# Mixture-of-experts results on Trainium2: scattered into one table per choice instead of gathered at the end

## The chip, the cores and the metric

The kernel runs on one core of one Trainium2 chip, in one launch. The metric is the time of that core in microseconds (us), a median of three runs. Engines are called as the profile calls them: PE (TensorE), DVE (VectorE), ACT (ScalarE), POOL (GpSimd), SP (SyncE, which only issues DMAs here). ACTq and SPq in the rows are the DMA queues of ACT and SP.

## The reference

The input x has 8 rows of 512 tokens with 128 channels, all float32. Four layers follow each other, each on a layer norm of x and added to x: a retention attention with 16 heads, an MLP of 16 blocks of which each token uses 4, a latent attention with 16 heads, and a mixture of 8 experts. The change touches the last one alone:

```python
logits = xf @ gate_w.T                      # xf: 4096 tokens x 128
probs = softmax(logits)
top_p, top_i = top_k(probs, 2)
w = top_p / (sum(top_p) + 1e-09)
capacity = int(1.25 * 4096 / 8)             # 640
oh = one_hot(top_i, 8)
rank = cumsum(oh, axis=0) - 1               # one count per choice k and expert e
keep = sum(rank * oh, axis=-1) < capacity
comb = einsum('tk,tke->te', w * keep, oh)
for e in range(8):
    y = silu(xf @ gate_proj_w[e].T) * (xf @ up_proj_w[e].T) @ down_proj_w[e].T
    out = out + comb[:, e:e + 1] * y
```

So a token has up to two expert results, one of its first and one of its second choice, and each is multiplied by its weight.

## The kernel before

**The passes.** The first three layers and the routing run as a pipeline over the 8 rows b. `stage_order` (line 94) is one list of stages, each with an offset that says which row it works on: in pass n the stages marked NEXT work on row n, FRONT on n − 1 and so on up to TAIL on n − 3 (`rows_of`, line 149, and `run_pass`, line 365). Every engine walks the same list and does its own part of each stage. Passes 0 to 2 are written out, 3 to 7 are a loop, 8 to 10 are written out again and have fewer and fewer stages.

**The routing of a row** is the stage "route" at the end of a pass. DVE computes, in a chain of linked steps (`route_rows`, line 1239; `link` waits for each result), the weights `ew` and for each of 512 x 2 choices a slot: queue (choice k, expert e) x 640 + rank, or a number past the end if the capacity is used up. Slots go to `put_at`; slots and weights also go to `route`, which SP copies into `route_all` (`keep_route`, line 442). POOL (`route_rows`, line 515) waits for that and issues eight indirect DMAs (line 523), one for each choice and 128 tokens, which scatter the normed tokens `xn3` into the table `queue_x` in DRAM: 16 queues of 640 rows of 128 words. Then it waits until they have landed and raises `fence_g` (line 529), since `xn3` is also the buffer `o_tm` into which DVE's stage "sums" of the next row writes (line 1202). In the repeated passes POOL's next job, `q_dec` (line 512), comes behind this wait; PE needs it at line 757.

**The experts.** There are 16 queues n, one for each choice and expert, first choices first. For each, SP loads rows and weights two buffers ahead (`load_queue`, line 460), PE transposes the rows (965), DVE copies them out of PSUM (1292), PE multiplies by the gate and up weights (975, 976), ACT applies Silu (689), DVE multiplies (1301), PE multiplies by the down weights (987). ACT evicts the result in one piece of 128x640 (679) and stores it to the table `queue_y` (681), in the order of the queue. PE's order is that of `pe_pair` (992), where the down product of a queue runs between the gate and up products of the next.

**The end.** After queue 7's results are stored, POOL gathers every token's first-choice result out of `queue_y` (548), 32 indirect DMAs for 8 rows x 4 tiles of 128 tokens; after queue 15's the 32 of the second choice. SP loads `x_mid`, the value of x before this layer, into `x_sum` in one DMA of 2 MB (483). DVE adds weight x result to it, one 128x128 tile at a time (1320), first all of the first choice, then the second in three groups of rows (`LAST_ROWS`), and SP stores each group's rows as they are summed (487).

**The start.** Constants are loaded by SP and ACT (428, 430, 557), ACT's first copy loads its function table behind them, and between passes 0 and 1 ACT zeroes `queue_x` with ten DMAs of 512 KB (663).

## Time and profile before

| | |
|---|---|
| time, median of 3 runs (lowest, highest) | 965.16 us (964.37, 965.71) |
| time of the profiled execution | 967.68 us |
| its span | 965.9 us |
| granted TensorE clock, mean over the span | 0.837 of full speed |
| busy: PE, DVE, ACT, POOL | 721.1, 555.7, 352.2, 191.3 us |
| bytes moved by DMA | 41.91 MB |

The span runs from the first to the last record of the profiled execution. Its own time is 1.8 us longer, which is what lies around it. An engine's busy time counts its operations, not what it waits for; for POOL an indirect DMA counts as an operation, since POOL writes its descriptors. A busy PE says little about the end of the kernel, where PE has no work at all: the share of time in a stage, and who waits for whom in it, has to be read from the timeline of that stage.

### The profile page before, as it was taken

To read this page: it belongs to the slowest core of one execution; us is meant where nothing else is said; L and a number is where in the kernel's file an instruction comes from. 1 tells how busy PE (TensorE), PEld (TensorE's weight loads), DVE (VectorE), ACT (ScalarE), POOL (GpSimd) and SP (SyncE) were. 2 spreads that over 40 slices of the span, in tenths; PEclk is the share of its full clock that TensorE was granted. 3 is DMA by queue.
4 is the path that set the end of the run, shared out by engine and by line. 5 is a ranking of instruction groups with operands and counts; after the bars stand their busy time and mean duration, and the time that the engine had idled before them with its cause. 6 is when DMAs were issued, how large, how long until landed. Compare 5 with 4: busy or idle time off the path is not lost.

```text
span 965.9 us, 17005 instructions
## 1 busy us (share of the span) xinstructions
PE 721.1 (75%) x5748; PEld 441.5 (46%) x5748; DVE 555.7 (58%) x1867; ACT 352.2 (36%) x479; POOL 191.3 (20%) x175
## 2 busy tenths in 40 slices
PE   3667698789869878978887898697686268988700
PEld 2344354545444545545454544444433247766600
DVE  4646656775777667776866777756434423333423
ACT  3013455246235514633551563463342023222200
POOL 4000100010401211040122104014004110037175
PEclk9869779959986996997799799888657579999955
DMA  4500000000000000000000000000000123455514
GB/s 119 217 12 2 11 1 1 12 12 2 22 22 0 11 22 11 0 22 11 11 8 17 18 0 23 12 1 21 14 1 24 51 74 126 128 152 182 191 47 128
DMA packets 33382, 41.91 MB, mean 43 GB/s; under 512 B 7472, under 2 KB 23601, under 8 KB 33216
## 3 DMA queue, kind: packets, MB, share of 16 engines
q1 hardware_dynamic: 22592, 21.51, 7.4%
q10 hardware_dynamic: 6656, 11.55, 3.3%
q0 software_dynamic: 4096, 8.35, 2.6%
q8 instruction: 23, 0.38, 0.2%
q14 instruction: 15, 0.12, 0.0%
HBM read 22.50 MB, written 18.87 MB: 43 GB/s over the span
## 4 chain that ended last, share of the span: by engine, by line
issue 48%; PE 30%; POOL 7%; DVE 7%; ACT 3%; DMA 3%; ACTq 1%; POOLq 0%; DVEq 0%
PE ps L859 5%; PE ps L975 4%; POOL queue_x L523 4%; PE ps L987 4%; PE ps L976 4%; POOL y_got L548 2%; PE ps L709 2%; PE ps L885 2%; DMA queue_x<-xn,put_at 2%; PE ps L796 2%; DVE probs L1103 1%; ACTq L557 1%; PE ps L818 1%; PE ps L739 1%; DVE pt L1292 1%
## 5 line engine op out<-in xcount | busy, mean ns | idle before, releaser
L630 ACT ACTIVATE pt<-ps 128x2048 f32<-128x2048 f32 x80 | 150.2, 1878 | 157.5 <-PE ps L859 157.5
L859 PE MATMUL ps<-qkaT 12*128 12x128 f32 (+3 forms) x1024 | 124.6, 602 | 34.3 <-issue 13.2
L885 PE MATMUL ps<-pt,vv 128*32 128x128 f32 (+3 forms) x1024 | 96.9, 502 | 0.5 <-DVE pt L1198 0.5
L1197 DVE SCALAR_TENSOR_TENSOR pt<-pt,causal 128x1024 f32<-128x1024 f32 (+1 forms) x80 | 84.0, 1050 | 20.5 <-ACT pt L630 19.8
L1103 DVE TENSOR_TENSOR probs<-ps,decay 128x2048 f32<-128x2048 f32 x32 | 73.3, 2291 | 30.8 <-PE ps L739 30.8
L507 POOL TENSOR_TENSOR xr<-xr,b 128x512 f32<-128x512 f32 x8 | 31.0, 3879 | 299.7 <-DVE xn L1076 299.7
L859 PEld LDWEIGHTS ps<-qkaT 12*128 12x128 f32 x1024 | 52.3, 245 | 69.5 <-issue 47.5
L1301 DVE TENSOR_TENSOR pt<-pt,ps 128x320 f32<-128x320 f32 x64 | 31.2, 487 | 83.6 <-ACT pt L689 83.6
L523 POOL DMA_INDIRECT queue_x<-xn,put_at x64 | 74.5, 1164 | 21.6 <-issue 21.6
L1198 DVE TENSOR_SCALAR pt<-pt 128x1024 f32<-128x1024 f32 (+1 forms) x80 | 63.3, 791 | 0.0
L709 PE MATMUL ps<-ident,xn 128*128 128x128 f32 x160 | 31.1, 329 | 41.5 <-DVE xn L1076 27.6
L561 ACT ACTIVATE qkaT<-ps 128x512 f32<-128x512 f32 x64 | 35.9, 596 | 68.8 <-PE ps L709 68.8
L975 PE MATMUL ps<-pt 128*128 128x320 f32 x128 | 47.7, 455 | 16.5 <-DVE pt L1292 11.9
L689 ACT ACTIVATE pt<-ps 128x320 f32<-128x320 f32 x64 | 28.0, 437 | 85.0 <-PE ps L976 83.1
L519 POOL TENSOR_TENSOR pool_one<-pool_one 1x1 f32<-1x1 f32 x8 | 1.5, 183 | 258.9 <-DVE route L1268 258.9
L885 PEld LDWEIGHTS ps<-pt,vv 128*32 128x32 f32 x1024 | 27.1, 116 | 50.1 <-issue 41.8
L548 POOL DMA_INDIRECT qkaT<-queue_y,get_at x32 | 31.9, 998 | 88.0 <-DMA queue_y<-pt 78.5
L976 PE MATMUL ps<-pt 128*128 128x320 f32 x128 | 46.0, 442 | 0.0
L739 PE MATMUL ps<-q_lanes,kT 32*128 32x512 f32 x256 | 37.6, 657 | 11.2 <-DVE probs L1103 10.0
L987 PEld LDWEIGHTS ps<-pt 128*128 128x128 f32 x320 | 40.5, 192 | 5.8 <-issue 1.1
L709 PEld LDWEIGHTS ps<-ident,xn 128*128 128x128 f32 x160 | 22.8, 170 | 44.4 <-issue 42.6
L987 PE MATMUL ps<-pt 128*128 128x128 f32 x320 | 40.8, 275 | 0.9 <-ACT pt L679 0.9
(177 smaller groups left out, 1217.2 us busy)
## 6 DMA issues: line engine op xcount, KB each, us to landing
queue_x<-pt ACTq DMA_DIRECT2D x10, 512.0 KB, 4.9
pt<-queue_x SPq DMA_DIRECT2D x16, 320.0 KB, 3.5
queue_y<-pt ACTq DMA_DIRECT2D x16, 320.0 KB, 3.9
x_in<-in_x SPq DMA_DIRECT2D x8, 256.0 KB, 2.8
x_mid<-xb SPq DMA_DIRECT2D x8, 256.0 KB, 2.0
pt<-in_w_eg SPq DMA_DIRECT2D x16, 128.0 KB
pt<-in_w_eu SPq DMA_DIRECT2D x16, 128.0 KB
pt<-in_w_ed SPq DMA_DIRECT2D x16, 128.0 KB, 2.0
```

The source lines that it names most:

```text
L523: pool.indirect_dma_start(queue_x[:, :], bass.IndirectOffsetOnAxis(ap=put_at[:, j, k:k + 1], axis=0), xn3[:, j, :], None, bounds_check=SLO ...
L548: pool.indirect_dma_start(y_got[k][:, b, tile_of(j)], None, queue_y[0:NE * CAP * (k + 1), :], bass.IndirectOffsetOnAxis(ap=get_at[:, b, 2 ...
L630: S.activation(pt[:, n % SLOTS_PT, :, :].rearrange("p g c -> p (g c)"), quad, ACT.Exp, scale=QK_SCALE)\
L709: m = PE.transpose(bank(name)[:, tile_of(j)], src(j), ident[:])
L859: m = PE.matmul(ps[:, 4 + g, col:col + T - t0], kaT[r, k, tile_of(c)], qaT[r, k, t0:T], start=True, stop=True)
L885: m = PE.matmul(acc[32 * g:32 * g + 32, t0:T], vv[:, c, u, g, lane_of, :], p[:, g, col:col + T - t0], start=start, stop=stop)
L975: PE.matmul(gu_ps[:, t % 2, 0:HALF], wg[:, w, tile_of(mm)], x_half, start=True, stop=True)
L976: PE.matmul(gu_ps[:, t % 2, 512:512 + HALF], wu[:, w, tile_of(mm)], x_half, start=True, stop=True).then_inc(gu_full, 1)
L987: m = PE.matmul(y_ps[:, tile_of(j)], act_h[:, w, mm, tile_of(j)], wd[:, w, mm, :], start=(mm == 0), stop=(mm == 1))
L1103: V.tensor_tensor(probs[:, c % 2, :, :].rearrange("p h t -> p (h t)"), quad, decay[:].rearrange("p h t -> p (h t)"), ALU.mult).then_inc(qu ...
L1197: V.scalar_tensor_tensor(out=own, in0=own, scalar=P_LO, in1=mask, op0=ALU.max, op1=ALU.min)
L1198: V.tensor_scalar(rest, rest, P_LO, P_HI, ALU.max, ALU.min).then_inc(pt_ready, 1)
```

## The change

Each row that is scattered into `queue_x` is three words longer: 128 values, the two weights of the token (times keep), and the token's row number, which POOL advances by 512 for every row b (`row_id`). So a queue carries with it where each result belongs and by what it is multiplied. In the expert stage DVE copies row numbers and weights of a queue out of `xq` (two copies of 128x5); ACT evicts the result in five pieces of 128x128, each scaled by its weights, into one of four buffers; and POOL scatters it with five indirect DMAs into `y_rows[k]`, one table in DRAM for each choice with one row per token. Unused slots carry row number 32768, past the end, which the scatter leaves out. Both tables are zeroed at the start by SP, for tokens without a result.

At the end the tables are read by plain DMAs, the first in one of 2 MB, the second in eight of 256 KB issued by SP and ACT in turn, and DVE adds them without a weight, 128x512 at a time. The store of `queue_y`, the copy `route_all`, all gathers and their index computation are gone. The loops of ACT and DVE over the queues are written out. The core of the diff:

```diff
+XW = D + TOPE + 1
+PUT = 16 * CT
+YBUF = 4
+ZEROS = SLOTS // 1024 + TOPE * B * T // 1024
...
-        queue_x = dram("queue_x", [SLOTS, D])
-        queue_y = dram("queue_y", [SLOTS, D])
+        queue_x = dram("queue_x", [SLOTS, XW])
+        y_rows = [dram(f"y_rows{k}", [B * T, D]) for k in range(TOPE)]
...
-        xn3 = sb("xn3", [TOK, NT, D])
+        xn3 = sb("xn3", [TOK, NT, XW])
...
+        row_id = xn3[:, :, XW - 1].bitcast(u32)
+        to_row, of_row = sb("to_row", [TOK, NQ, CT], u32), sb("of_row", [TOK, NQ, CT])
...
-                      (causal[:], io["c_causal"]), (queue_of[:], io["c_queue"]), (wo[:], io["wo"]),
+                      (causal[:], io["c_causal"]), (queue_of[:], io["c_queue"]), (tok[:], io["c_tok"]), (wo[:], io["wo"]),
...
@@ SP
+            sp.wait_ge(zeros_ready, 2)
+            for y in y_rows:
+                for z in range(B * T // 1024):
+                    sp.dma_start(y[1024 * z:1024 * z + 1024, :].rearrange("(p r) c -> p (r c)", r=8),
+                                 late[:, 8 * XW:8 * XW + 1024]).then_inc(queue_zeroed, 16)
...
-            def keep_route(b):
-                sp.wait_ge(route_ready, b + 1)
-                sp.dma_start(route_all[:, b, :], route[:].rearrange("p a c -> p (a c)")).then_inc(route_kept, 16)
...
+                else:
+                    sp.wait_ge(x3_kept, 16 * (B + 1))
+                    sp.dma_start(x_sum, x_mid.rearrange("b p c -> p b c")).then_inc(x_back, 16)
                 with sp.Fori(NE // 2 * k + (k == 0), NE // 2 * (k + 1)) as i:
                     for w in range(2):
                         load_queue(i, w, k)
...
+            for q in range(YBUF):
+                sp.wait_ge(y_put[q], PUT * NE // YBUF)
+            sp.dma_start(y_got[0], y_rows[0].rearrange("(b p j) c -> p b (j c)", b=B, p=TOK)).then_inc(y0_back, 16)
+            for b in range(0, B, 2):
+                for q in range(YBUF):
+                    sp.wait_ge(y_put[q], PUT * NQ // YBUF)
+                sp.dma_start(y_got[1][:, b, :], y_of_row[1][b]).then_inc(y1_back[b], 16)
+            for b in range(0, B, 2):
+                sp.wait_ge(summed, b + 1)
+                sp.dma_start(out_rows[b], x_sum[:, b, :].rearrange("p (j c) -> p j c", j=NT)).then_inc(out_done, 16)
...
@@ POOL
-                pool.wait_ge(fence_g, 2 * b + 1)
+                pool.wait_ge(fence_g, 3 * b + 1)
                 pool.wait_ge(route_ready, b + 1)
+                G.tensor_tensor(row_id, row_id, row_step[:, 0:NT], ALU.add).then_inc(fence_g, 1)
+                pool.wait_ge(fence_g, 3 * b + 2)
                 G.tensor_tensor(pool_one[:], pool_one[:], pool_one[:], ALU.add).then_inc(fence_g, 1)
...
+            def put_rows(n):
+                pool.wait_ge(y_ready, n + 1)
+                for j in range(CT):
+                    pool.indirect_dma_start(y_rows[n // NE][:, :],
+                                            bass.IndirectOffsetOnAxis(ap=to_row[:, n, j:j + 1], axis=0),
+                                            yq[:, n % YBUF, j, :], None, bounds_check=B * T - 1, oob_is_err=False)\
+                        .then_inc(y_put[n % YBUF], 16)
...
@@ ACT
+            def keep_results(n):
+                after(act, y_put[n % YBUF], PUT * (n // YBUF))
                 act.wait_ge(queue_done, n + 3)
+                act.wait_ge(row_of_ready, n + 1)
+                for j in range(CT):
+                    ins = S.activation(yq[:, n % YBUF, j, :], y_ps[:, tile_of(j)], ACT.Copy, scale=of_row[:, n, j:j + 1])
+                ins.then_inc(y_ready, 1)
...
@@ DVE
-                v.wait_ge(route_kept, 16 * (b + 1))
...
-                link(V.tensor_tensor(slot_g, slot[:], keep[:], ALU.mult))
-                link(V.scalar_tensor_tensor(out=slot[:], in0=keep[:], scalar=-PAST_END, in1=slot_g,
-                                            op0=ALU.mult, op1=ALU.add))
+                link(V.scalar_tensor_tensor(out=slot[:], in0=slot[:], scalar=-PAST_END, in1=keep[:],
+                                            op0=ALU.add, op1=ALU.mult))
                 V.tensor_scalar(put_at[:], slot[:], PAST_END, None, ALU.add)
-                V.tensor_tensor(weight, ew[:], keep[:], ALU.mult).then_inc(route_ready, 1)
+                V.tensor_tensor(xn3[:, :, D:D + TOPE], ew[:], keep[:], ALU.mult).then_inc(route_ready, 1)
...
                 V.tensor_copy(xqT[:, w, :], xqT_psum[:, 0:CAP]).then_inc(xqT_ready, 1)
+                V.tensor_copy(to_row[:, n, :], xq[:, w, :, XW - 1].bitcast(u32))
+                V.tensor_copy(of_row[:, n, :], xq[:, w, :, D + k]).then_inc(row_of_ready, 1)
...
+            v.wait_ge(y0_back, 16)
+            for b in range(B):
+                V.tensor_tensor(x_sum[:, b, :], x_sum[:, b, :], y_got[0][:, b, :], ALU.add).then_inc(first_summed, 1)
+
+            for b in range(B):
+                v.wait_ge(first_summed, b + 1)
+                v.wait_ge(y1_back[b], 16)
+                V.tensor_tensor(x_sum[:, b, :], x_sum[:, b, :], y_got[1][:, b, :], ALU.add).then_inc(summed, 1)
```

Two places where instructions stand in another order. The first is SP at the end of the expert stage: before, the last loads of the loop, the load of `x_sum` and the stores.

```order
L468 DMA pt<-in_w_ed 128x256
L478 REGISTER_ALU
L478 COMPARE_AND_BRANCH
L483 DMA probs<-x_mid 128x8x512
L487 DMA out<-probs 128x4x128 x8
L190 UNCONDITIONAL_BRANCH
```

Now the load of `x_sum` stands between SP's two loops over queues, that is ahead of the rows of queue 8 (`pt<-queue_x`, which is `xq`) and the weights behind them:

```order
L476 DMA pt<-in_w_ed 128x256
L489 REGISTER_ALU
L489 COMPARE_AND_BRANCH
L488 DMA probs<-x_mid 128x8x512
L489 UNCONDITIONAL_BRANCH
L489 ISA
L471 ISA
L471 DMA pt<-queue_x 128x655
```

The one load has moved up by the 8 queues of the second loop, and everything that SP issues for queue 8 is behind it in the same DMA queue.

The second place is POOL in the repeated passes. Before, a route was one small operation, eight scatters, one small operation, and then the next pass's `q_dec`:

```order
L517 ISA
L518 REGISTER_ALU
L519 TENSOR_TENSOR pool_one<-pool_one 1x1
L523 DMA queue_x<-xn,put_at 10240x128 x8
L526 REGISTER_ALU
L527 REGISTER_ALU
L529 TENSOR_TENSOR pool_one<-pool_one 1x1
L536 REGISTER_ALU
L536 COMPARE_AND_BRANCH
L512 TENSOR_TENSOR q_dec<-qT,qdecay 128x512
```

Now it is:

```order
L539 ISA
L540 REGISTER_ALU
L541 TENSOR_TENSOR xn<-xn,row_step 128x4
L542 REGISTER_ALU
L543 TENSOR_TENSOR pool_one<-pool_one 1x1
L547 DMA queue_x<-xn,put_at 10240x131 x8
L550 REGISTER_ALU
L551 REGISTER_ALU
L553 TENSOR_TENSOR pool_one<-pool_one 1x1
L560 REGISTER_ALU
L560 COMPARE_AND_BRANCH
```

One operation on 128x4 and a wait for it came in ahead of the scatters, and each of the eight scatters carries 131 words a row instead of 128.

## Rows read from the trace of the kernel before

**Rows 1.** The page of the profile, its first line

```profile
span 965.9 us, 17005 instructions
```

**Rows 2.** Timeline of ACT, 895 to 966 us: start us, us, engine, line, operation, out<-in, count [idle before]

```profile
903.18 0.70 ACT L679 ACTIVATE pt<-ps 128x640 f32<-128x640 f32 x1 [0.45 <-PE ps L987]
...
906.00 0.44 ACT L689 ACTIVATE pt<-ps 128x320 f32<-128x320 f32 x1 [2.12 <-PE ps L976]
...
911.47 0.70 ACT L679 ACTIVATE pt<-ps 128x640 f32<-128x640 f32 x1 [0.45 <-PE ps L987]
...
914.84 0.70 ACT L679 ACTIVATE pt<-ps 128x640 f32<-128x640 f32 x1 [2.67 <-PE ps L987]
```

**Rows 3.** Timeline of POOL, 895 to 966 us: the first and the last of 32 gathers

```profile
918.57 0.99 POOL L548 DMA_INDIRECT y_got<-queue_y,get_at  x1 [19.60 <-DMA queue_y<-pt]
...
959.03 1.00 POOL L548 DMA_INDIRECT y_got<-queue_y,get_at  x1 [0.30 <-issue]
```

**Rows 4.** Line 757 on PE, why it sat idle: releaser: us in all, times

```profile
  POOL q_dec L512: 11.9, 5
```

**Rows 5.** Timeline of POOL, 225 to 262 us, the end of a route in a repeated pass

```profile
252.03 0.97 POOL L523 DMA_INDIRECT queue_x<-xn,put_at  x1 [0.30 <-issue]
254.41 0.18 POOL L529 TENSOR_TENSOR pool_one<-pool_one 1x1 f32<-1x1 f32 x1 [1.40 <-DMA queue_x<-xn,put_at]
254.73 1.26 POOL L512 TENSOR_TENSOR q_dec<-qT,qdecay 128x512 f32<-128x512 f32 x1
```

**Rows 6.** Timeline of DVE, 722 to 796 us, first step of the last row's sums

```profile
746.81 0.36 DVE L1205 RECIPROCAL den_r<-ps 128x32 f32<-128x32 f32 x1 [8.27 <-POOL pool_one L529]
```

**Rows 7.** Timeline of ACT, 0 to 130 us

```profile
12.98 0.45 ACTq L557 DMA_DIRECT2D w_gate<-in_w_gate  x1
...
13.47 1.28 ACT L561 ACT_TABLE_LOAD   x1 [13.47 <-issue]
...
20.83 0.81 ACT L596 ACTIVATE v_lanes<-ps 128x128 f32<-128x128 f32 x4
...
23.63 10.44 ACTq L663 DMA_DIRECT2D queue_x<-pt  x9
...
45.89 0.78 ACT L602 ACTIVATE retT<-ps,gbias,gscale 128x512 f32<-128x512 f32 x1 [22.05 <-DVE gbias L1137]
```

**Rows 8.** Timeline of POOL, 722 to 796 us, first scatter of route 6

```profile
733.51 1.82 POOL L523 DMA_INDIRECT queue_x<-xn,put_at  x1 [0.57 <-issue]
```

**Rows 9.** DMA issues by line: count, KB each, median us from issue to landing

```profile
pt<-queue_x SPq DMA_DIRECT2D x16, 320.0 KB, 3.5
...
probs<-x_mid SPq DMA_DIRECT2D x1, 2048.0 KB, 9.5
...
out<-probs SPq DMA_DIRECT2D x8, 256.0 KB, 2.9
...
queue_x<-xn,put_at POOLq DMA_INDIRECT x64, 2.2
```

**Rows 10.** Timeline of SP, 895 to 966 us: the load of x_sum

```profile
903.66 0.40 SPq L483 DMA_DIRECT2D probs<-x_mid  x1
```

**Rows 11.** Timeline of DVE, 895 to 966 us: the 32 sums of the first choice

```profile
913.57 9.87 DVE L1320 SCALAR_TENSOR_TENSOR probs<-qkaT,route_all,probs  x32 [2.04 <-DMA probs<-x_mid]
```

**Rows 12.** The page, costliest groups: busy us, mean ns | idle before

```profile
L1103 DVE TENSOR_TENSOR probs<-ps,decay 128x2048 f32<-128x2048 f32 x32 | 73.3, 2291 | 30.8 <-PE ps L739 30.8
```

**Rows 13.** Windows: A:B, us, busy of each engine (count), PEclk, DMA share, GB/s

```profile
29.00:32.00 3.00, 3.00 (x42) 1.95 (x38) 2.29 (x1) 0.00 (x0) 0.00 (x0) 0.53 1.02 404
...
948.00:950.00 2.00, 0.00 (x0) 0.00 (x0) 0.00 (x0) 0.00 (x0) 1.39 (x3) 0.50 1.05 296
```

**Rows 14.** Chain of waits, 722 to 796 us: one linked step of the route

```profile
766.20 0.18 DVE slot L1265
```

**Rows 15.** Timeline of SP, 826 to 850 us: the load of queue 8's rows

```profile
837.71 0.34 SPq L463 DMA_DIRECT2D pt<-queue_x  x1
```

**Rows 16.** Timeline of PE, 834 to 850 us: the transposes of queue 8

```profile
844.59 0.71 PE L965 MATMUL ps<-ident,pt 128*128 128x128 f32 x5
```

173 lines of the change are left out of this document (68 added, 105 removed).

## Prediction

> **What bounds the kernel now.** The profiled execution has a span of 965.9 us [rows 1] and a time of 967.68 us; the median of the three runs shown is 965.16 us, 2.5 us less. I work out the change of the span and take it from both. What a measurement of this kernel can tell from no change is about 0.2%, 1.9 us.
>
> I read the end first, since the change replaces it. ACT's last two evictions of expert results start at 911.47 and 914.84 us [rows 2]. After them POOL issues 32 gathers, from 918.57 to 959.03 us [rows 3]: 40.46 us over 31 steps, 1.305 us each. So the last 50.4 us of the span (965.9 − 915.5) are ruled by POOL's issue of one choice's gathers; the DMA engines are nearly idle, and VectorE's sums wait. Then I read the expert stage: its period is about 8.3 us for each of the 16 queues (evictions at 903.18 and 911.47 us [rows 2]), and ACT waits for TensorE in it. Last I read the eight route steps in front of it. In the repeated passes TensorE waits for POOL's q_dec, 11.9 us in 5 waits [rows 4], and q_dec stands behind the eight scatters of a route and their landing [rows 5]; in the last passes VectorE waits 8.27 us for the same chain [rows 6]. So what a route step costs on POOL counts fully.
>
> **The end, −23.7 us.** *POOL.* It now issues five scatters per queue, 5 × 1.3 = 6.5 us, under the period of 8.3, so it keeps up through the stage. But the last two results come only 3.4 us apart [rows 2], so its last ten scatters run as one block. ACT evicts in five pieces instead of one: one piece was 0.70 us [rows 2], four pieces of 128x128 took 0.81 us [rows 7], so I take 1.1 us and y_ready of queue 14 comes at 912.6 us. With about 0.75 us from signal to scatter (0.57 us of it are seen as the idle time ahead of a first scatter [rows 8], 0.14 us lie between two steps of POOL [rows 5]) the ten start at 913.35; the last starts 9 × 1.3 later, at 925.05, and lands 2.2 us on [rows 9], at 927.3 us. Queue 15's own results are ready by 916 us: it is the queue on POOL that decides here, not TensorE.
>
> *Loads, sums, output.* Both x_sum and the first table are in by then: the 2 MB load of 903.66 us [rows 10] is now the first table's; the one of before landed in time for sums at 913.57 us [rows 11], and the eight first sums end by about 919. The second table is 8 loads of 256 KB, four on each queue, 8 sums and 8 stores. A sum of 128x512 is 0.57 us by a quarter of a larger one of 2.291 us [rows 12], and 1.23 us by four of the 32 sums of 9.87/32 us each [rows 11]; I take 0.66, near the row of its own operation. If only latency counts: 2.9 us for the first load, as for a store of its size [rows 9], 8 × 0.66 us, 0.4 us of issue [rows 10], 2.9 us to landing: 927.3 + 11.5 = 938.8 us. If the DMA engines are full: 2.1 MB of loads at 404 GB/s and 2.1 MB of stores in 512-byte pieces at 296 GB/s, both seen at a share above 1.0 [rows 13], are 5.2 + 7.1 = 12.3 us; a store's 2.9 us leave 2.0 beyond its moving (256 KB at 296 GB/s is 0.9), and issuing the first loads takes 0.6: 942.2 us. Loads and stores overlap and the engines have work throughout, so I take the second, 942.2 against 965.9: **−23.7 us**. Ends: −27.1 (latency only), and −20.8 (all 4.2 MB at the stores' rate, 14.2 us, and 1 us of waits: 945.1).
>
> **Route steps, +1.0 us.** VectorE loses one linked step, 0.20 us with its gap (0.18 busy) [rows 14]. POOL gets row_id + step on 128x4 ahead of its fence: its smallest operation is 0.18 us and the next follows 0.14 us after [rows 5], so +0.32 (nobody's cover: the scatters stand behind it). The eight scatters carry 131 words instead of 128: nothing of that length is in the trace. If POOL's time goes by rows, its 0.97 us stays [rows 5]; if the landing grows by the bytes, 2.2 us [rows 9] grows by 2%. I take +0.1 us on each wait that ends in a landing, hardly more than the bytes ask. That is −0.20 + 0.32 + 0.1 = +0.22 per step if VectorE's gain counts fully, and seven steps have someone waiting for all of it (5 waits of TensorE, 2 of VectorE); the wait for the route's copy, which also goes, gives a little back. So +1.5 less some 0.5: **+1.0**, with ends −1.6 (only VectorE's 8 × 0.20 counts) and +4 (0.5 us for each of 8). The Trainium skill (DMA: Bandwidth & Descriptors, How a descriptor splits into AXI transactions) says that a piece which does not begin at a multiple of 256 bytes costs more transactions than its length asks, which speaks against rows of 524 bytes. By it, eight rows on each engine, up to 8 beats more each at the page's 32 bytes and 27 GiB/s per engine, an estimate of 0.07 us on each scatter's landing, the term would be 1.5 instead of 1.0 us and the time 945.5.
>
> **Start, +0.5 us.** One constant more is issued on ACT, ahead of its table load. Issues follow each other by 0.49 us (12.98 to 13.47) [rows 7], and the first copy, which TensorE waits for, stands right behind the table load: **+0.5**. POOL's new memsets wait for the constants: the last is issued at 13.5 us, lands by 16.5 at the 2.9 us of a 256 KB store [rows 9], and they take 1 to 2.5 us (q_dec, 512 words a partition with two inputs, takes 1.26 [rows 5]); TensorE, ACT and VectorE wait for them only ahead of work at 23 us or so. The zeroing grows from 5.2 to 9.6 MB, on two queues: at 404 GB/s [rows 13] 24 us from about 18, over by 42 us. ACT's issues of it from 23.63 took 10.44 us (9 of the 10) and could take twice that; its next work starts at 45.89 us, 22.05 us after the one before [rows 7]. I cost it at nothing; at 296 GB/s [rows 13] it would be over by 50 us and hold ACT for 4.
>
> **The load of x_sum, +2.0 us.** It moves from the end of SP's list to ahead of queue 8's rows, on the same queue. That queue's load was issued at 837.71 us [rows 15] and its transposes started at 844.59 [rows 16]: 6.9 us of cover, of which the load needs 3.5 [rows 9]. Now 2 MB stand in front, 5.2 us at 404 GB/s [rows 13], with one issue of 0.4 us more. 0.4 + 5.2 + 3.5 = 9.1, less 6.9: 2.2 us, and the two weight loads behind have about the same. TensorE has no slack to give it back: **+2.0**, ends 0 and +4 (the 2 MB load took 9.5 us in all [rows 9]).
>
> **Nothing**: ACT's five pieces take 0.4 us more than the one, and behind the one ACT idles 2.12 us until TensorE's next products [rows 2]; without this cover it is 16 × 0.4 = 6 us. VectorE's two copies of 128x5 stand behind the copy that TensorE waits for and ahead of work that waits for ACT. The stores of results and of the route by the hardware queues go, and were waited for by POOL alone. Sum: −23.7 + 1.0 + 0.5 + 2.0 = −20.2: span 945.7, profiled time 947.5, median **945.0 us**.
>
> **Rivals.** *(A) As worked out*, 945 us, 940 to 950 by itself.
> *(B) The rows of 131 words cost POOL more; slower than before.* If POOL has to write two pieces for a row over 512 bytes, each scatter of a route grows by up to its own 0.97 us. Seven routes wait for all eight and the last for four: 60 × 0.97 = 58 us, 1003 us. It decides from 20.2/60 = 0.34 us per scatter. For it: no scatter of that length was seen, and these chains are the waited-for ones [rows 4, 6]. Against: gathers into SBUF and scatters out of it cost the same 0.97 to 1.0 us [rows 3, 5], which looks like a price per row.
> *(C) The long straight-line code of ACT and VectorE is fetched late.* 20.2/16 = 1.26 us per queue would undo the gain: 965 us. Against: 32 gathers without a loop keep their 1.305 us [rows 3].
> *(D) The sums hold POOL up.* The eight first sums of the new kernel run beside POOL's last scatters. A scatter beside VectorE's clamps took 1.82 us [rows 8] where another took 0.97 [rows 5]; two such are +1.7 us, four +3.4: 948 us. Against: the sums of before ran until 923.4 us, beside four of the 1.305 us gathers [rows 3, 11], and these kept 1.0 us. The Trainium skill (GPSIMD Engine Reference, Specifications) says that GpSimd's way to SBUF contends with VectorE instructions with two SBUF inputs. By that rule alone (D) is what happens; the gathers beside the sums disagree, so its chance stays small.
> *(E) The tail is bound by latency*, and x_sum's load finds its cover: 945.0 − 3.4 − 2.0 = 939.6 us. Against: loads and stores together ask the DMA engines for more than the 11.5 us of that path.
>
> **Numbers.** A 0.66, B 0.06, C 0.03, D 0.09, E 0.16. A, D and E are faster; of B a small half of the range near zero and of C give "same" 0.02, the rest slower 0.06. Faster 0.92. The range takes A with its bounds, D and E, and some of TensorE's clock: the granted clock moved between 0.53 and 1.0 in this kernel [rows 13], and a shift of a few waits in ten passes may land it elsewhere: 937 to 954 us.
>
> **What would show it.** Right: ten scatters in one block from 913 to 926 us plus the shifts, y1 loads right behind, DMA share near 1 for 12 us, the span's end 17 us after the last scatter's start; one wait of TensorE of 1 to 3 us on the rows of queue 8; route scatters of 0.97 us and waits of TensorE for q_dec of about 2.6 us. Wrong: scatters of a route over 1.1 us, scatters of results over 1.3 us apart, no wait at queue 8, an expert period other than 8.34 us, or TensorE held at the start by the zeroing.

## The result, and the profile after

The changed kernel takes 933.05 us (median of 4 runs, 928.74 to 943.34), the kernel before, measured beside it, 964.76 us (4 runs): a ratio of 0.967, interval [0.9604, 0.9735]. A second measurement of both gave 0.967 again [0.9635, 0.9713], and in all later ones the kernel before had medians of 963 to 967 us, with single executions from 956 to 970 us. Ratios compare the faster executions alone where those of one kernel fell into two groups, so in the table further down a median and its ratio need not fit together (978.4 us and 1.001). The forecast was 945.0 us with a range of 937 to 954: the direction was right and the size was not, by 12 us. The profiled execution took 935.02 us; its page has these lines:

```profile
span 933.2 us, 16772 instructions
...
L568 POOL DMA_INDIRECT y_rows<-pt,to_row x80 | 78.8, 985 | 75.6 <-ACT pt L702 55.8
```

The span is 32.7 us shorter than the 965.9 of [rows 1]. I cut both at three places that each kernel has: the end of the first route (POOL's last `pool_one` of row 0), that of the eighth, and the start of ACT's last eviction.

| stretch | before, us | after, us | change | forecast |
|---|---|---|---|---|
| start to the end of route 1 | 254.41 | 247.85 | −6.6 | +0.5 |
| end of route 1 to end of route 8 (at 778.87, 763.00) | 524.46 | 515.15 | −9.3 | +1.0 |
| to the start of the last eviction (914.84, 905.98) | 135.97 | 142.98 | +7.0 | +2.0 |
| from there to the span's end | 51.0 | 27.2 | −23.8 | −23.7 |

**The end** came out within 0.1 us of the forecast, in part by luck, as shown further down. The timelines of POOL, ACT, DVE and SP in the kernel after (start us, us, engine, line, operation, out<-in, count, [idle before]) answer to [rows 2, 3, 10, 11]:

```profile
904.09 0.97 POOL L568 DMA_INDIRECT y_rows<-pt,to_row  x1 [2.21 <-ACT pt L702]
905.37 1.50 POOL L568 DMA_INDIRECT y_rows<-pt,to_row  x1 [0.30 <-issue]
907.17 1.50 POOL L568 DMA_INDIRECT y_rows<-pt,to_row  x1 [0.30 <-issue]
908.97 0.97 POOL L568 DMA_INDIRECT y_rows<-pt,to_row  x1 [0.30 <-issue]
...
916.63 0.97 POOL L568 DMA_INDIRECT y_rows<-pt,to_row  x1 [0.30 <-issue]
```

```profile
901.92 1.40 ACT L702 ACTIVATE pt<-ps,of_row 128x128 f32<-128x128 f32 x5 [0.44 <-PE ps L1010]
905.98 1.40 ACT L702 ACTIVATE pt<-ps,of_row 128x128 f32<-128x128 f32 x5 [2.65 <-issue]
918.94 1.87 ACTq L717 DMA_DIRECT2D y_got<-y_rows  x4
923.82 4.53 ACTq L720 DMA_DIRECT2D out<-probs  x4
```

```profile
903.46 4.97 DVE L1329 TENSOR_TENSOR probs<-probs,qkaT 128x512 f32<-128x512 f32 x8 [1.46 <-DMA qkaT<-y_rows]
922.49 5.27 DVE L1334 TENSOR_TENSOR probs<-probs,y_got 128x512 f32<-128x512 f32 x8 [14.06 <-DMA y_got<-y_rows]
```

The windows of the same stretch (A:B, us, busy of each engine, granted clock, DMA share, GB/s) show why latency alone did not set it:

```profile
918.93:933.20 14.27, 0.00 (x0) 0.00 (x0) 5.12 (x8) 0.00 (x0) 0.00 (x0) 0.50 0.90 294
```

Ten scatters are one block of 12.5 us between the first start and the last, the loads follow 2.3 us after the last start, and then the DMA engines have a share of 0.90 for 14.3 us. The last eviction starts 4.06 us behind the one before it, where it was 3.37 us in the kernel before [rows 2]. Two scatters took 1.50 us; both lie beside the first sums of DVE (903.46 to 908.43). So does the scatter of 904.09, which kept its 0.97.

**The load of x_sum** cost more than forecast. SP's timeline, and the transposes that open queues 8 to 10 on PE (these answer to [rows 15, 16]):

```profile
821.85 0.39 SPq L488 DMA_DIRECT2D probs<-x_mid  x1
822.63 0.33 SPq L471 DMA_DIRECT2D pt<-queue_x  x1
```

```profile
820.96 0.71 PE L988 MATMUL ps<-ident,pt 128*128 128x128 f32 x5
...
832.34 1.33 PE L988 MATMUL ps<-ident,pt 128*128 128x128 f32 x5 [2.87 <-DMA pt<-queue_x]
...
843.39 0.71 PE L988 MATMUL ps<-ident,pt 128*128 128x128 f32 x5
```

The queues beside these two take 8.34 us. The one that waits takes 11.38, which is 3.0 more where 2.0 to 2.2 was forecast, and the one behind it takes 11.05 too. It doesn't wait for its rows; its five transposes take 1.33 us where they take 0.71 elsewhere, and the granted clock of 832.34 to 843.39 is 0.70. Wait and clock together are 5.75 us, not 2.0.

**The passes** are the surprise: 9.3 us shorter where the forecast had them 1.0 longer. The lengths from route end to route end are 88.6, 85.0, 85.1, 81.8, 83.2, 68.6, 32.3 us before and 84.8, 82.1, 82.0, 81.7, 83.4, 68.2, 33.0 after, so all of the gain lies in the first three. Windows of the first two passes, before:

```profile
254.41:343.04 88.63, 74.80 (x636) 42.87 (x636) 61.11 (x214) 38.67 (x49) 15.50 (x13) 0.85 0.03 12
343.04:428.02 84.98, 71.46 (x636) 41.52 (x636) 61.03 (x214) 38.56 (x49) 15.49 (x13) 0.88 0.04 12
```

and after:

```profile
247.85:332.63 84.78, 72.52 (x636) 42.80 (x636) 60.62 (x213) 38.49 (x50) 15.34 (x14) 0.86 0.04 13
332.63:414.75 82.12, 68.61 (x636) 40.22 (x636) 60.46 (x213) 38.33 (x50) 15.17 (x13) 0.92 0.04 13
```

Both have the same 636 matmuls per pass and nearly the same work on the other engines. What differs is the last column but two, the granted clock, and with it PE's busy time: 74.8 us at 0.85, 68.6 at 0.92. In a pass of 82 us the clock is 0.50 (1.2 GHz) in two stretches of 3.4 and 10.3 us, from 18 and 28 us behind the route's end; in the pass of 88.6 us it is 0.50 from 3.5 to 7 us and again for 24 us from 27 on.

The route's chain itself also got shorter, not longer. Here are DVE and POOL at the end of a route before (row 2):

```profile
412.22 0.22 DVE L1254 TENSOR_TENSOR rank_oh<-ps,oh 128x64 f32<-128x64 f32 x1
...
413.83 0.17 DVE L1267 TENSOR_SCALAR put_at<-slot 128x8 uint32<-128x8 f32 x1
...
415.80 1.21 DVE L1197 SCALAR_TENSOR_TENSOR pt<-pt,causal 128x1024 f32<-128x1024 f32 x1
...
420.23 0.44 DVE L1180 TENSOR_TENSOR rot_a<-qa_tm,cos 128x272 f32<-128x272 f32 x1 [0.46 <-ACT qa_tm L616]
```

```profile
414.88 1.02 POOL L523 DMA_INDIRECT queue_x<-xn,put_at  x1 [0.54 <-issue]
416.20 1.67 POOL L523 DMA_INDIRECT queue_x<-xn,put_at  x1 [0.30 <-issue]
418.17 1.84 POOL L523 DMA_INDIRECT queue_x<-xn,put_at  x1 [0.30 <-issue]
420.31 1.20 POOL L523 DMA_INDIRECT queue_x<-xn,put_at  x1 [0.30 <-issue]
421.82 0.97 POOL L523 DMA_INDIRECT queue_x<-xn,put_at  x1 [0.30 <-issue]
```

and after:

```profile
399.40 0.22 DVE L1276 TENSOR_TENSOR rank_oh<-ps,oh 128x64 f32<-128x64 f32 x1
...
400.72 0.17 DVE L1285 TENSOR_SCALAR put_at<-slot 128x8 uint32<-128x8 f32 x1
...
402.68 1.22 DVE L1219 SCALAR_TENSOR_TENSOR pt<-pt,causal 128x1024 f32<-128x1024 f32 x1
```

```profile
401.05 0.20 POOL L541 TENSOR_TENSOR xn<-xn,row_step 128x4 uint32<-128x4 uint32 x1 [28.46 <-DVE xn L1286]
...
402.05 1.02 POOL L547 DMA_INDIRECT queue_x<-xn,put_at  x1 [0.55 <-issue]
403.37 1.38 POOL L547 DMA_INDIRECT queue_x<-xn,put_at  x1 [0.30 <-issue]
405.06 1.84 POOL L547 DMA_INDIRECT queue_x<-xn,put_at  x1 [0.31 <-issue]
407.20 0.97 POOL L547 DMA_INDIRECT queue_x<-xn,put_at  x1 [0.30 <-issue]
...
414.75 0.18 POOL L553 TENSOR_TENSOR pool_one<-pool_one 1x1 f32<-1x1 f32 x1 [1.48 <-DMA queue_x<-xn,put_at]
```

From rank_oh to put_at it is 1.32 us instead of 1.61: the link (0.20) and 0.09 for the wait on the route's copy, which had long landed. From put_at to the first scatter it is 1.33 instead of 1.05: row_id and its fence. But the scatters give this back. A scatter that starts while DVE multiplies by the causal mask (two inputs in SBUF) is longer by nearly what is left of that operation: that of 416.20 before, with the causal product running until 417.01, took 1.67 us instead of 0.97, and that of 403.37 after, with the product running until 403.90, took 1.38. The fourth scatter of before started 0.08 us inside rot_a and took 1.20; that of after started 0.21 us ahead of rot_a, ran beside it and kept 0.97. In all the stretch from rank_oh to the route's end is 15.80 us before and 15.35 after. The Trainium skill (GPSIMD Engine Reference, Specifications) says that GpSimd's interfaces to SBUF contend with DVE instructions of two SBUF inputs; with these rows, and with the two of 1.50 us above, the trace agrees. It doesn't happen each time: the scatter of 904.09 started within those sums too and the fourth one here just ahead of rot_a, and both took 0.97 us.

### The profile page after: what moved, and what is told of

It is laid out like the page before. It is cut to its first block and busy times, and to the rows that moved or that the text cites. A ratio compares the mean times of both kernels' runs of the same rounds, so it can differ in the third digit from the quotient of the medians.

```text
span 933.2 us, 16772 instructions
## 1 busy us (share of the span) xinstructions
PE 708.9 (76%) x5748; PEld 436.5 (47%) x5748; DVE 546.7 (59%) x1839; ACT 362.8 (39%) x543; POOL 206.3 (22%) x204
## 5 line engine op out<-in xcount | busy, mean ns | idle before, releaser
L882 PE MATMUL ps<-qkaT 12*128 12x128 f32 (+3 forms) x1024 | 119.6, 581 | 34.8 <-issue 13.5
L568 POOL DMA_INDIRECT y_rows<-pt,to_row x80 | 78.8, 985 | 75.6 <-ACT pt L702 55.8
L882 PEld LDWEIGHTS ps<-qkaT 12*128 12x128 f32 x1024 | 51.2, 240 | 69.6 <-issue 48.5
L1321 DVE TENSOR_TENSOR pt<-pt,ps 128x320 f32<-128x320 f32 x64 | 31.3, 489 | 83.2 <-ACT pt L709 83.2
L547 POOL DMA_INDIRECT queue_x<-xn,put_at x64 | 71.6, 1119 | 21.9 <-issue 21.9
L732 PE MATMUL ps<-ident,xn 128*128 128x128 f32 x160 | 31.0, 328 | 43.2 <-DVE xn L1098 27.5
L998 PE MATMUL ps<-pt 128*128 128x320 f32 x128 | 48.9, 466 | 16.9 <-DVE pt L1310 11.9
L999 PE MATMUL ps<-pt 128*128 128x320 f32 x128 | 46.7, 447 | 0.0
L762 PE MATMUL ps<-q_lanes,kT 32*128 32x512 f32 x256 | 36.5, 640 | 12.7 <-DVE probs L1125 11.5
```

Source lines behind the costliest of these rows:

```text
L547: pool.indirect_dma_start(queue_x[:, :], bass.IndirectOffsetOnAxis(ap=put_at[:, j, k:k + 1], axis=0), xn3[:, j, :], None, bounds_check=SLO ...
L568: pool.indirect_dma_start(y_rows[n // NE][:, :], bass.IndirectOffsetOnAxis(ap=to_row[:, n, j:j + 1], axis=0), yq[:, n % YBUF, j, :], None, ...
L732: m = PE.transpose(bank(name)[:, tile_of(j)], src(j), ident[:])
L882: m = PE.matmul(ps[:, 4 + g, col:col + T - t0], kaT[r, k, tile_of(c)], qaT[r, k, t0:T], start=True, stop=True)
L998: PE.matmul(gu_ps[:, t % 2, 0:HALF], wg[:, w, tile_of(mm)], x_half, start=True, stop=True)
L999: PE.matmul(gu_ps[:, t % 2, 512:512 + HALF], wu[:, w, tile_of(mm)], x_half, start=True, stop=True).then_inc(gu_full, 1)
```

## The experiments

Below, "stretch" is the time from rank_oh to the end of the route, "wait" TensorE's idle time until q_dec behind it, and "passes" the first four lengths from route end to route end, all read from the timelines of one profiled execution of each kernel; the stretch is that of row 2. "Time" is a median, and "ratio" is to the kernel before, measured beside it.

| run | stretch | wait, row 1 | passes, us | time, us | ratio |
|---|---|---|---|---|---|
| before | 15.80 | 2.53 | 88.6 85.0 85.1 81.8 | 963 to 967 | |
| before, q_dec ahead | 15.59 | none | 84.8 85.9 84.8 85.7 | 958.1 | 0.994 |
| before + early x_sum | 15.81 | 2.53 | 88.7 85.2 85.1 81.8 | 972.3 | 1.009 |
| before + wide rows | 15.88 | 2.60 | 88.7 88.7 88.7 84.5 | 974.4 | 1.015 |
| the same + row_id | 15.88 | 2.59 | 88.6 88.7 88.7 88.2 | 978.4 | 1.001 |
| before, link fewer | 15.47 | 2.20 | 84.8 82.0 82.2 84.3 | 949.7 | 0.989 |
| before, no link, no copy | 15.47 | 2.20 | 84.8 82.1 82.0 81.8 | 954.2 | 0.988 |
| after | 15.35 | 2.21 | 84.8 82.1 82.0 81.7 | 933.1 | 0.967 |
| after again | 15.36 | 2.06 | 84.6 82.1 82.0 81.6 | 929.8 | 0.967 |
| after, x_sum late, sums behind, q_dec ahead | 15.62 | none | 85.6 85.7 85.1 82.1 | 940.0 | 0.976 |
| after, x_sum late, sums behind | 15.37 | 2.20 | 82.2 84.6 82.1 81.6 | 922.5 | 0.957 |
| after, x_sum late | 15.35 | 2.06 | 84.6 82.1 82.1 81.6 | 928.1 | 0.963 |
| after, link back | 15.57 | 2.29 | 84.9 82.2 82.2 84.4 | 940.4 | 0.978 |
| after, copy back | 15.51 | 2.25 | 84.8 82.2 82.3 84.5 | 936.0 | 0.973 |
| after, two links more | 15.91 | 2.59 | 88.7 88.8 88.7 88.2 | 959.3 | 0.989 |
| after, 2 POOL steps more | 15.35 | 2.04 | 84.6 82.1 82.0 82.9 | 945.8 | 0.977 |
| after, 5 POOL steps more | 16.66 | 4.04 | 85.6 88.1 85.6 86.7 | 970.9 | 1.004 |

Three things are not in the table. The profiled execution need not be a typical one: it is the fastest of ten with 5 POOL steps more (957.96 us), the longest of ten for the kernel before with q_dec ahead (970.69), and one of the longer for wide rows with row_id (982.61). The length between the ends of routes 6 and 7 varies too: it is 63.0 to 63.2 us in four of the ten profiles of the change and its variants, 68.2 to 68.9 in the other six, and 65.0 to 68.7 in the seven with gathers at the end. The change itself shows both, 68.2 and then 63.2. And the first route ends between 246.5 and 257.1 us whatever was edited: 252.0 us in the mean of the seven profiles with gathers, 252.3 in that of the ten others. So a few us of any difference between two of these times can come from places that the four passes do not show.

**x_sum late.** The load goes back behind the last expert loads, ahead of the first table's:

```diff
-                else:
-                    sp.wait_ge(x3_kept, 16 * (B + 1))
-                    sp.dma_start(x_sum, ...)
...
+            sp.wait_ge(x3_kept, 16 * (B + 1))
+            sp.dma_start(x_sum, x_mid.rearrange("b p c -> p b c")).then_inc(x_back, 16)
             for q in range(YBUF):
                 sp.wait_ge(y_put[q], PUT * NE // YBUF)
```

> The changed kernel with the load of x_sum moved back behind the last expert loads, just ahead of the load of the first table. Theory: the wait for queue 8's rows (2.87 us of idle PE) and the half clock of the queue behind it (periods of 11.38 and 11.05 us in place of 8.34) are the price of the early load, 5.8 us; without it the 16 periods are 8.3 us each, the two 2 MB loads at the end are still in before the first sums are wanted (4.2 MB at 404 GB/s from 894 us, over by about 906), and the time falls by 5 to 6 us against the changed kernel. Rival: the wait moves: the first sums or the scatters at the end start later and give 2 us or more back, so that the gain is under 4 us.

928.12 us (922.98 to 930.87), ratio 0.9629 [0.9593, 0.9665]. No queue waits and queues 7 and 8 take 8.34 us, and the expert stage (last route's end to last eviction's start) is 137.3 us against 143.0 and 142.6 in the two profiles of the change; the end stays at 27.5. So the early load costs 5.3 to 5.7 us, and nothing at the end needed it early. The median is only 1.7 us below that of the repeated run (929.78), and the profiled execution is 1.1 us longer: its first route ended 6.2 us later (256.15 against 249.92), in code that is the same in both. So the gain is read from the stage, and the medians alone do not show it.

**Early x_sum in the kernel before.**

```diff
+                else:
+                    sp.wait_ge(x3_kept, 16 * (B + 1))
+                    sp.dma_start(x_sum, x_mid.rearrange("b p c -> p b c")).then_inc(x_back, 16)
```

> The kernel before with one edit of the change alone: the load of x_sum ahead of queue 8's rows. Theory: PE waits about 3 us for these rows, the granted clock then falls to half and the next queue takes about 2.7 us more, 5 to 6 us in all and nothing comes back at the end, where the gathers rule: 970 us where the kernel before takes 965. Rival (my prediction's term): a wait of 2 us and nothing behind it, 967 us.

972.29 us, ratio 1.009 [1.0057, 1.0123]: 0.9% slower. The two queues take 11.34 and 10.88 us, the stage 141.6 instead of 136.0, and the end is 51.1 us as before. This is the load's price alone, in the other kernel: +5.6.

**Wide rows in the kernel before.**

```diff
-        queue_x = dram("queue_x", [SLOTS, D])
+        queue_x = dram("queue_x", [SLOTS, XW])
...
-        xn3 = sb("xn3", [TOK, NT, D])
+        xn3 = sb("xn3", [TOK, NT, XW])
```

> The kernel before with rows of 131 words in xn3, queue_x and xq and nothing else (three unused words set to zero once). Theory: POOL's scatter stays at 0.97 us and its landing at 2.2 us grows by 0.1 us or so, at most +1 us over the eight routes; any larger move of the passes in either direction is where TensorE's granted clock falls, not the rows. Rival: the wider rows or the other addresses of xn3 make the passes faster by themselves, and this kernel already shows the 16 us by which the passes of the changed kernel are shorter: 949 us.

974.43 us, ratio 1.015 [1.0101, 1.02]. Scatters of 131 words take 0.97 us as those of 128 do, so rival B's price does not exist; the landing takes 1.47 instead of 1.39 us. That 0.08 us would be 0.6 us over eight routes. The rest is the passes: 88.7 three times, then 84.5, with the clock at 0.50 right behind the first three of these routes.

**The change once more**, unchanged:

> The changed kernel once more, unchanged, for the spread of its passes and of the stages behind them. If the 16 us by which its passes were shorter in the one profile come from the change, its last route ends at 763 us (within 2 us) here too, and the kernel before, run beside it, stays near 965. If they come from where the granted clock falls, the end of the last route moves by several us from run to run in both kernels, and their times overlap less than the medians say: 928 to 943 us against 958 to 966 us as seen so far.

929.78 us, 0.9674 [0.9635, 0.9713]. The first four passes repeat to 0.2 us (84.6, 82.1, 82.0, 81.6), so their lengths are mostly a property of the kernel, not of an execution; in one later profile of a variant the first two changed places (82.2, 84.6). The fifth and sixth lengths do not repeat: 82.2 and 63.2 us here, 83.4 and 68.2 in the first profile, so that the end of route 1 to that of route 8 is 508.2 us here and 515.2 there. Nor does the end of the first route (249.92 against 247.85). The −6.6 us of the first line in the table of stretches is of that kind, and I do not count it to the change.

**One link fewer in the kernel before.**

```diff
-                link(V.tensor_tensor(slot_g, slot[:], keep[:], ALU.mult))
-                link(V.scalar_tensor_tensor(out=slot[:], in0=keep[:], scalar=-PAST_END, in1=slot_g,
-                                            op0=ALU.mult, op1=ALU.add))
-                V.tensor_scalar(put_at[:], slot[:], PAST_END, None, ALU.add)
+                link(V.scalar_tensor_tensor(out=slot_p[:], in0=slot[:], scalar=-PAST_END, in1=keep[:],
+                                            op0=ALU.add, op1=ALU.mult))
+                V.tensor_scalar(put_at[:], slot_p[:], PAST_END, None, ALU.add)
+                V.tensor_tensor(slot_g, slot[:], keep[:], ALU.mult)
```

> The kernel before with VectorE's chain ahead of the scatters one linked step shorter, as in the change, and nothing else of it (narrow rows, the route's copy, the gathers at the end stay). Open: which edit makes the steady passes of the change 82 us long where those of before are 85. Theory L (the link decides): the passes between the ends of the routes of rows 1 to 5, before 88.6, 85.0, 85.1, 81.8 us, become 84.8, 82.1, 82.0, 81.7, that is 10 us in all, and the time goes from 963 to 953. Rival (the link alone is worth its 0.20 us per pass): passes of 84.8 to 88.5, the time 961 to 963.

949.74 us, 0.9885 [0.9838, 0.9933]. A step of 0.20 us eight times brings 11 us by the ratio and 14 by the medians. The first three passes are those of the change, the fourth is 84.3; the four together are 7.1 us shorter than before.

**Wide rows and row_id in the kernel before** (beside the edit above, the addition on POOL and its fence):

> The kernel before with rows of 131 words and, in each route step of POOL, the addition to the row numbers and its fence, as in the change; VectorE's chain, the route's copy and the end stay as they were. The run with wide rows alone had passes of 88.7, 88.7, 88.7, 84.5, 83.4 us. Theory P (POOL's later scatters decide where TensorE's clock falls): passes of 82 us and a time near 955. Rival (each such step costs its own 0.3 us): passes as with wide rows alone or 0.3 us longer, the time 973 to 976.

Passes of 88.6, 88.7, 88.7, 88.2 us, in an execution of 982.61 us; four of the eleven took 959.6 to 969.1 us and have no profile, so this run alone doesn't refute theory P (the one further down without link and copy does, since it has the change's passes without POOL's step). What it shows is the stretch, which is that of wide rows alone, 15.88 us: put_at to first scatter +0.28, second scatter 1.39 instead of 1.67. Within the stretch row_id costs nothing.

**The link put back in the change.**

```diff
-                link(V.scalar_tensor_tensor(out=slot[:], in0=slot[:], scalar=-PAST_END, in1=keep[:],
-                                            op0=ALU.add, op1=ALU.mult))
+                link(V.tensor_tensor(slot_g[:], slot[:], keep[:], ALU.mult))
+                link(V.scalar_tensor_tensor(out=slot[:], in0=keep[:], scalar=-PAST_END, in1=slot_g[:],
+                                            op0=ALU.mult, op1=ALU.add))
```

> The change with the one linked step of VectorE put back (slot times keep as a step of its own). Theory L: the passes go back from 84.8, 82.1, 82.0, 81.7 to 88.6, 85 us, the time from 930 to 940. Rival: passes 0.2 us longer each, the time 930 to 932.

940.40 us, 0.9778 [0.9702, 0.9854]. The time is what theory L said, the passes are not: 84.9, 82.2, 82.2, and only the fourth goes to 84.4. Of the 15 us between this profile's span (942.7) and that of the change once more (928.0), the four passes are 3.4; most of the rest is the first route's end (3.8) and the sixth length (5.4), which vary by themselves, so the agreement of the time is luck. The link alone does not make the passes of before.

**The copy and its wait put back in the change** (with a table of zeros that nothing reads):

```diff
+            def keep_route(b):
+                sp.wait_ge(route_ready, b + 1)
+                sp.dma_start(route_all[:, b, :], ...).then_inc(route_kept, 16)
...
+                v.wait_ge(route_kept, 16 * (b + 1))
```

> The change with the route's copy by SP and VectorE's wait for it put back (what is copied is a table of zeros that nothing reads). Theory C (the copy and its wait decide the place of the low clock): passes go back to 85 to 88.6 us, the time from 930 to 940. Rival (the copy had long landed, nobody waits): passes of 82 us and the time of the change within 2 us.

935.96 us (930.48 to 946.77), 0.9732 [0.9629, 0.9834]: in the four passes it does what the link does, to 0.2 us in each. Both are small delays of DVE, and the kernel before has both. That was the next theory.

**Two links more in the change** (slot times keep, twice, ahead of the step shown above):

> The change with two linked steps of VectorE more ahead of the scatters (slot times keep, twice, read by nothing). So far the stretch from rank_oh to the end of a route's scatters orders the runs: 15.35 us in the change (first passes 84.7, 82.1, 82.0, 81.7 us), 15.46 to 15.57 in the three runs between (84.8, 82.2, 82.2, 84.4), 15.80 to 15.88 in the kernel before and its two relatives with wide rows (88.6, then 85 or 88.7). Theory S (the length of that stretch decides in which of few patterns TensorE's clock falls): 15.8 us here, passes of 88.6 and 85 or more, the time from 930 to 943 or more. Rival (VectorE's steps do not matter, the route's copy and the gathers' kernel around it do): 15.8 us, passes of 82 to 84.6, the time 931 to 937.

959.33 us, 0.9894 [0.982, 0.9968]: 0.40 us more in a chain of DVE, 0.56 in the stretch, and 26 us more time, of which 24 are in the four passes. A window of its second pass:

```profile
344.63:433.41 88.78, 74.86 (x636) 42.94 (x636) 61.42 (x215) 38.67 (x49) 15.31 (x13) 0.85 0.04 12
```

This run also has the early load of x_sum. Windows of the queue that waits for it and the next, here:

```profile
853.32:864.19 10.87, 7.51 (x43) 5.81 (x42) 3.26 (x8) 4.55 (x14) 5.12 (x7) 1.00 0.84 284
864.19:872.59 8.40, 7.40 (x42) 5.89 (x43) 2.60 (x7) 1.75 (x4) 4.75 (x5) 1.00 0.34 117
```

and in the change:

```profile
820.96:832.34 11.38, 7.52 (x44) 5.81 (x42) 3.27 (x8) 4.55 (x14) 5.64 (x7) 0.99 0.87 274
832.34:843.39 11.05, 10.05 (x41) 7.52 (x42) 2.60 (x7) 1.75 (x4) 4.24 (x5) 0.70 0.25 87
```

The wait is 0.5 us shorter (PE idle 2.37 against 2.87 us), but here the clock stayed at 1.00 and the next queue took its 8.4 us. In all eight profiles with the early load TensorE waited 2.1 to 3.0 us. In six of them the clock fell and the two queues took 5.1 to 6.1 us more together; in this one and in that with five POOL steps it did not, and they took 2.6 and 2.5 us more. The length of the wait doesn't tell the two kinds apart: the clock fell behind waits of 2.06 and 2.26 us and not behind 2.27 and 2.37.

**Two POOL steps more in the change** (0.27 us each, ahead of the scatters):

```diff
                 pool.wait_ge(fence_g, 5 * b + 2)
+                G.tensor_tensor(no_step[:], no_step[:], no_step[:], ALU.add).then_inc(fence_g, 1)
+                pool.wait_ge(fence_g, 5 * b + 3)
+                G.tensor_tensor(no_step[:], no_step[:], no_step[:], ALU.add).then_inc(fence_g, 1)
+                pool.wait_ge(fence_g, 5 * b + 4)
```

> The change with two small steps more on POOL ahead of a route's scatters (0.32 us each with its fence), VectorE's chain as in the change. Theory S: the stretch is 15.35 plus 0.64 us, less what the second scatter (1.38 us beside VectorE's work) gives back, at most 0.4: 15.6 to 16.0 us, and the passes go to 84.4 us or more, from 15.8 on to 88.6; time 936 to 950. Rival (only VectorE's own timing counts): passes as in the change plus at most 0.6 us each, time 930 to 935.

945.84 us, 0.9767 [0.9708, 0.9826], where the change has 0.967. The first scatter starts 0.54 us later, and the third takes 1.24 instead of 1.84: the stretch is 15.35 us still, and the first three passes are those of the change. In these passes it did not tell the theories apart, since it did not lengthen the stretch. Behind the fifth route it did: the first two scatters take 1.87 and 1.73 us, the stretch is 16.23 us instead of 15.09, and TensorE waits 3.76 us:

```profile
588.61 0.46 PE L784 MATMUL ps<-qT,past 128*128 128x128 f32 x2 [3.76 <-POOL q_dec L534]
```

The clock is at 0.50 from 3.4 us behind this route's end, and the pass is 86.6 us instead of 83.4, as theory S says.

**No link and no copy in the kernel before** (the route is written straight into route_all):

> The kernel before with VectorE's chain one linked step shorter and the route written straight into its table, without SP's copy and VectorE's wait for it; narrow rows, no row numbers, the gathers at the end as before. Theory S: the stretch from rank_oh to the end of the scatters is 15.3 to 15.4 us and the passes are those of the change, 84.7, 82.1, 82.0, 81.7 us, all of the 16 us that the change gained ahead of the expert stage; time 947 to 949. Rival (the change's passes need its POOL step or its wide rows too): passes of 84.8, 82.0, 82.2, 84.4 as with the link alone, time 950 to 953.

954.22 us, 0.9883 [0.9826, 0.994]; passes of 84.8, 82.1, 82.0, 81.8, 83.2, 68.2, 32.2. So the passes of the change come whole from these two edits of DVE's chain, with narrow rows, without row_id, and with the gathers at the end. They are worth 10 us between routes 1 and 8 of the profile (514.3 us against 524.5) and 11 by the ratio, and neither edit needs the scattered results. The length of the stretch alone is not the rule, though: stretch (15.47) and wait (2.20) are those of the run with the link alone, whose fourth pass is 2.6 us longer.

**Five POOL steps more in the change** (as with two):

> The change with five small steps more on POOL ahead of a route's scatters, VectorE's chain as in the change. Two such steps had moved the first scatter 0.54 us later and left the stretch from rank_oh to the scatters' end at 15.35 us, since the scatters then met less of VectorE's work; the passes stayed 84.6, 82.1, 82.0 us. Five are 1.35 us; 0.7 us of the scatters' lengthening is left to give back. Theory S (the length of the stretch decides): 15.4 us or more; at 15.8 or above passes of 85 to 88.7, time over 945; at 15.4 to 15.6 the passes of the runs between. Rival (VectorE's own chain ahead of put_at decides, and POOL's lateness is covered): the stretch grows past 15.8 and the passes stay 82 to 83, time 933 to 945.

970.94 us (957.96 to 971.83), 1.0038 [0.9995, 1.0082]. The first scatter starts 2.05 us later than in the change, not 1.35, since POOL's last small operation ahead of it ran beside the causal product (410.73 to 411.95):

```profile
410.74 1.26 POOL L553 TENSOR_TENSOR pool_one<-pool_one 1x1 f32<-1x1 f32 x1
```

The stretch is 16.66 us, DVE's chain ahead of put_at is untouched, and the passes are 85.6, 88.1, 85.6, 86.7, 90.1 in an execution of 957.96 us: a later end of the scatters is enough to lengthen them. TensorE waits for q_dec behind it. PE's timeline at the start of the first pass before, of the first after, and of the second here:

```profile
256.23 0.48 PE L757 MATMUL ps<-qT,past 128*128 128x128 f32 x2 [2.53 <-POOL q_dec L512]
```

```profile
249.68 0.48 PE L780 MATMUL ps<-qT,past 128*128 128x128 f32 x2 [2.29 <-POOL q_dec L534]
```

```profile
338.40 0.59 PE L790 MATMUL ps<-qT,past 128*128 128x128 f32 x2 [4.04 <-POOL q_dec L534]
```

Windows right behind these three waits (the granted clock is the last column but two):

```profile
256.22:260.00 3.78, 3.77 (x44) 1.96 (x45) 1.78 (x3) 0.00 (x0) 0.00 (x0) 0.72 0.00 0
```

```profile
249.68:253.00 3.32, 3.32 (x54) 2.12 (x58) 2.06 (x3) 0.00 (x0) 0.00 (x0) 1.00 0.00 0
```

```profile
338.40:342.00 3.60, 3.60 (x42) 2.19 (x42) 0.32 (x1) 0.00 (x0) 0.00 (x0) 0.53 0.00 0
```

I read the same five waits in the fifteen profiles that have them. Behind 17 of 18 waits of 2.58 to 4.51 us the clock was at 0.50 within 5 us of the route's end; behind two of the eight of 2.51 to 2.53 us (those of the kernel before and of its version with the early load, the first pass in each); behind none of 49 of up to 2.30 us. Passes with such a fall are 85.6 to 90.1 us long, the others 81.6 to 85.2. That looked like the whole cause, and it made a bold prediction: take the wait away.

**q_dec ahead of the scatters in the kernel before.** qT is ready some 20 us before the route ends, so POOL can make q_dec first:

```diff
             def route_rows(b):
+                if not isinstance(b, int) or b + 3 < B:
+                    lanes(b + 3)
                 pool.wait_ge(fence_g, 2 * b + 1)
...
-            stages = {"best": best, "lanes": lanes, "route": route_rows}
+            stages = {"best": best, "route": route_rows}
```

> The kernel before with one thing changed: POOL makes q_dec of the next row ahead of a route's scatters instead of behind their landing (qT is ready 20 us before that landing). In all runs so far the stretch behind TensorE's wait for q_dec ran at a granted clock of 1.0 where the wait was 2.3 us or less, and fell to 0.50 where it was 2.6 to 4.5 us; at 2.5 us it fell in one pass of four, the one of 88.6 us. Theory W (it is this wait): no wait for q_dec, no fall right behind the routes, passes that are 2.5 us shorter than the best of before by the wait alone, 79 to 82 us instead of 88.6, 85.0, 85.1, 81.8; 341 us become 316 to 328; time 965 to 940 to 953. Rival (something else of the route ends at that moment, or the next wait, ACT's turn of the row, takes its place): a wait of 1.5 us or more with another releaser, passes as before less 1 us at most, time 960 to 965.

958.11 us, 0.994 [0.9897, 0.9983]. TensorE's four waits for q_dec (10.1 us) are gone, but its idle time in the four passes falls only from 53.0 to 47.2 us: it waits more for k_dec, rank_oh and others. The clock no longer falls right behind a route. Yet the gain is 0.6%, where theory W asked for 1.2 to 2.6%. The four passes of its profile (84.8, 85.9, 84.8, 85.7) are 341 us together, as before, but this is the longest of its ten executions (970.69 us), and the shorter ones have no profile.

**The same in the fastest version** (that of the next run):

> The best version so far (the change, x_sum's load late, the first sums behind the last scatter: 922.5 us) with q_dec of the next row made ahead of a route's scatters. Theory W: TensorE's five waits for q_dec, 10 us, go, and with them part of the low clock; passes of 79 to 80 us instead of 82; time 910 to 916. Rival (the place of the low clock moves to where it costs as much): passes of 82 us, time 920 to 925.

939.99 us, 0.9764 [0.9694, 0.9834], which is slower than the version it was to improve. A window of its first pass:

```profile
257.12:342.74 85.62, 73.23 (x644) 42.20 (x645) 61.11 (x213) 38.69 (x49) 15.19 (x14) 0.86 0.04 12
```

and of the first pass of the version without this edit:

```profile
248.33:330.54 82.21, 69.72 (x636) 41.12 (x636) 60.56 (x213) 38.38 (x50) 15.19 (x13) 0.90 0.04 13
```

8.6 us of waits for q_dec are gone in four passes, but TensorE's idle time falls only from 51.2 to 49.2 us (it waits 3.0 us more for retT, 2.0 for k_dec and 3.6 in three new places). Its busy time grows by 10 us and the passes by 8.0: in three of the four the clock is at 0.50 in one stretch of 24 us that begins 23 to 24 us behind the route's end, where the change mostly has 3.4 and 10.3 us with 7 us at full clock between. The other 13 us between the two profiled spans (941.7 against 920.7) come from the first route's end (8.8 us later) and the sixth length (5.2 longer), less 1 elsewhere; both of these vary in other runs too. The rival's mechanism held, at a higher price than its 920 to 925 us; theory W fell as a way to gain time.

**The first sums behind the last scatter**, with x_sum late: the fastest version.

```diff
             for n in range(NQ):
                 put_rows(n)
+            pool.wait_ge(fence_g, 3 * B + 1)
+            G.tensor_tensor(pool_one[:], pool_one[:], pool_one[:], ALU.add).then_inc(all_put, 1)
...
             v.wait_ge(y0_back, 16)
+            v.wait_ge(all_put, 1)
```

> The change with x_sum's load late (as in the first such run, 928 us) and VectorE's first eight sums held back until POOL has issued its last scatter. Theory (the two scatters of 1.50 us are slowed by the sums beside them): all ten of the last scatters 0.97 to 1.0 us, the block 1.0 us shorter, and the end from the last eviction's start to the span's end 26.3 us instead of 27.2 to 27.6; the first sums then fill the wait for the second table's loads. Rival (they are slow for another reason, or the sums end after the second table is in): 27 us or more. Time 926 to 929.

922.54 us (921.76 to 930.25), 0.9567 [0.9501, 0.9634]. The timeline of DVE at its end:

```profile
905.23 4.91 DVE L1332 TENSOR_TENSOR probs<-probs,qkaT 128x512 f32<-128x512 f32 x8 [14.88 <-POOL pool_one L576]
910.05 3.91 DVE L1337 TENSOR_TENSOR probs<-probs,y_got 128x512 f32<-128x512 f32 x6
```

All ten scatters take 0.97 us, and from the last eviction's start (894.33) to the span's end (920.7) it is 26.4 us, not 27.2 to 27.5. The forecast of this run, 26.3, held: those 1.06 us of the change came from the sums beside the scatters, and the sums fit into the wait for the second table.

## Why the prediction was wrong, and where it was right

- **The end, −23.7: the size was right** (−23.8), and the path too: POOL's block of ten scatters decides, then loads and stores fill the DMA engines. That it fits to 0.1 us is luck. ACT's five pieces took 1.40 us, not 1.1, and two scatters beside the sums cost 1.06 us; against this the ten scatters came 1.275 and not 1.3 us apart (0.2), loads, sums and stores took 14.3 us from the first load and not 14.9, and 0.7 us went into the stage ahead, since the last eviction starts later behind the one before it. The two slow scatters are rival D in small; I had given it 0.09 because gathers beside the sums of before kept 1.0 us. Those sums were of 128x128 with a scalar; these are of 128x512 with two whole inputs in SBUF. That this is what makes the difference was not tested. The prediction also took the scatter of 1.82 us [rows 8] to lie beside VectorE's clamps; it started at 733.51 us inside the causal product, which ran from 733.24 to 734.46 us.
- **Route steps, +1.0: this is the step that failed**, by sign and by size, in two of its parts. The first is the length of the chain. I added what each edit costs alone (−0.20, +0.32, +0.1, and some −0.07 for the wait for the route's copy, which measured −0.09) and left out that POOL's scatters run beside DVE's work: starting later, they met less of it, which took back all of row_id's 0.28 and 0.23 more. The chain is 0.45 us shorter, not 0.14 longer. The second is what the passes make of it. The forecast had each pass change by what its wait changes. The wait went from 2.53 to between 2.06 and 2.29 us, and the passes by 0.1 to 3.8 us, 9.9 us in four: PE's busy time for the same 636 matmuls per pass fell by 9.1 of these 9.9, so it is TensorE's clock, which I kept only as a part of the range ("some of TensorE's clock"). Two small delays of DVE decided 10 to 11 us here, and two links more 26.
- **x_sum early, +2.0: mis-sized**, 5.3 to 5.75. The first of the two queues took 2.2 to 3.1 us more, so the wait was right in kind and somewhat small; the term left out was that the clock falls around such a wait and the queue behind it takes 2.5 to 3.0 us more. In the two runs where it did not fall the load cost 2.5 and 2.6 us. This miss hid a part of the other one: without it the time would lie still further below the forecast.
- **Start, +0.5: not seen.** ACT's table load came at 13.33 us against 13.47 [rows 7], although one constant more is issued ahead of it; zeroing hid fully (ACT's first work after it at 45.36 us against 45.89).
- **Rivals.** B is refuted: 0.97 us per scatter at 131 words. What is left of it is 0.08 us in each landing. The estimate of 0.07 us that I had worked out from the Trainium skill (DMA: Bandwidth & Descriptors, How a descriptor splits into AXI transactions) is near this row, but no run here tells that rule from the greater length. C is refuted by the period of 8.34 us. E did not come: from the last scatter's landing to the end it took 14.3 us with a DMA share of 0.90, and E asked for 11.5.
- In the median, −31.7 us is −23.8 for the end, +6.6 to +7.0 for the expert stage (5.3 to 5.75 x_sum, 0.7 the last eviction, the rest ahead of the first queue), and about −15 for what lies ahead of it. Of these −15, the first four passes are −9.9 to −10.2; the rest can be the first route's end (−6.6 and −4.5 us in the two profiles) and the sixth length (−0.4 and −5.4), which vary between executions. How much of that rest is due to the change is not shown.

What stays open: why the low stretch is 3.4 + 10.3 us in one pass and 24 us in another. The wait for q_dec orders the runs in which it exists; the runs without it show that it isn't the cause of the long stretch. TensorE's busy time in the first 17.5 us behind the route is 13.09, 13.02, 13.09 and 13.08 us in the four passes of the change, all at a granted clock of 1.00, and the first of them has the long stretch; I have no run that isolates what chooses it.

## What to carry to other kernels

Where TensorE's granted clock moves within a repeated pass, compare the clock and the busy time of passes before any single wait: an edit of 0.2 us eight times moved 11 us here, and a version that took 8.6 us of waits for one operand away had passes that were 8 us longer. Look at the idle time of the whole pass, too: of those 8.6 us only 2.0 left it. Give such a term a range of its own in both directions, wide as the difference between the shortest and the longest pass that the trace already shows (82 and 88.6), times the number of passes. Price a POOL step together with what DVE does beside it, not from its own row alone. And when a bundle of edits wins, try its parts: here one (the early load) cost 5.5 us, and the fastest kernel is the change without it and with its first sums held back.

## What the runs showed of the hardware that I had not expected

- A scatter of 0.97 us that starts beside the product with the causal mask (DVE, two SBUF inputs) took 1.38, 1.67 and 1.84 us where 0.53, 0.81 and 0.99 us of the product were left: 0.41, 0.70 and 0.87 more. One whose last 0.39 us lay beside it took 1.02, and one that started 0.21 us ahead of rot_a (also two SBUF inputs) kept 0.97. A small operation of POOL, 0.18 us elsewhere, took 1.26 beside that product. A delay of POOL by 0.54 us was given back in full by this.
- With a wait for the route's copy ahead of it DVE's next linked step began 0.30 us behind the one before (413.13 to 413.43 us), without it 0.20.
- The first four pass lengths with their clock patterns came back to 0.2 us between two executions of the same kernel, while the sixth was 68.2 us in one and 63.2 in the other. They jumped by 3 to 4 us with a change of 0.3 to 0.45 us in one chain, and by up to 6.7 with 0.56.
- Passes of the same work took 82 us with the clock at 0.50 for 14 us of them, about 85 with 24 and 88.6 with 27. So the first 10 us more at 1.2 GHz cost about 0.3 us each, and the last 3, which lie right behind the route, about one each. With q_dec ahead of the scatters, passes with 27 us at 0.50 were 84.8 us long: where the low stretch lies counts, not its length alone.
